# A two-layer decoder on eight cores: cross attention steps one fill later, with flag arithmetic, weights' pieces and a turn moved

### Which function is being tuned?

```python
q = (query @ Wq + bq).reshape(B, Nq, H, D).transpose(0, 2, 1, 3)      # H = 16, D = 8, Nq = 256
k = (key_value @ Wk + bk).reshape(B, Nkv, H, D).transpose(0, 2, 1, 3) # Nkv = 512
v = (key_value @ Wv + bv).reshape(B, Nkv, H, D).transpose(0, 2, 1, 3)
attn = jnp.einsum('bhqd,bhkd->bhqk', q, k) * scale
attn = jnp.clip(attn, -CLAMP, CLAMP)
attn = jax.nn.softmax(attn, axis=-1)
attn = jnp.where(jnp.any(jnp.isnan(attn)), jnp.asarray(1.0 / Nkv, attn.dtype), attn)
x = jnp.einsum('bhqk,bhkd->bqhd', attn, v).reshape(B, Nq, Cq)
return x @ Wo + bo
...
x = x + _L0_attn_ref(_layernorm(x, axis=-1), ...)
x = x + _L0_xattn_ref(_layernorm(x, axis=-1), ctx_768, ...)
x = x + _L0_ffn_ref(_layernorm(x, axis=-1), ...)      # weights alpha * sign(w), gelu
x = x + _L1_attn_ref(_layernorm(x, axis=-1), ...)     # hyperbolic: log map, attention, exp map
x = x + _L1_xattn_ref(_layernorm(x, axis=-1), ctx_768, ...)
x = x + _L1_ffn_ref(_layernorm(x, axis=-1), ...)      # silu(gate) * up
```

### Which lines change?

- The lead of the steps over the fills in c0 and c1 goes from 3 to 4. By the keys, the copy of a unit's maxima then falls between the two exponentials of a pair, where it stood behind the second.
- The turn of the third group of products in c0 and c1 goes from behind the last group's products to the middle of them.
- The Gram products: 8 in the tail of a0 as before, 25 instead of 47 ahead of c0's stacks, and 4 behind each of c0's first fills until they are used up; there they take the place of three unused matmuls. In c1 the unused ones go to bank 6 and on for one fill more. The copy of the Gram bank moves from ScalarE's query stage to the second copy of maxima in c0.
- The flag's arithmetic on VectorE moves from behind maximum 20 to behind maximum 31, the last.
- The four pieces of the first MLP's weights on GpSimd move from between the units to behind all of them.
- A square root of one column is added on ScalarE between a1's attention and its tail, a1's last turn of queries and keys goes from key 3.9 to 2.0003, and two unused matmuls ahead of the last MLP are dropped.

```diff
--- before.py
+++ after.py
@@ -56,8 +56,8 @@
 
 WARM = dict(a0=25, a1=18, c1=6)
 STACK_BANK = (1, 2, 3, 0)
-GRAMS = (8, 47)
-NORM_WARM = dict(f1=5, a1=10, c1=8, f2=8)
+GRAMS = (8, 25, 4)
+NORM_WARM = dict(f1=5, a1=10, c1=8, f2=6)
 PIECE = 256
 
 
@@ -99,7 +99,7 @@
     c.unit_steps = c.unit_heads // c.hps
     c.unit_fills = 6 if kind == "causal" else 4
     c.fills = c.units * c.unit_fills
-    c.lead = 6 if kind == "causal" else 3
+    c.lead = 6 if kind == "causal" else 4
     c.turn_lag = 0.6
 
     c.pool_splits = kind == "cross"
@@ -130,7 +130,7 @@
         first = c.spg * (g + 1)
         if c.kind == "cross":
             products += [(first + kt, g, (kt,)) for kt in range(c.key_tiles)]
-            turns.append((first + c.key_tiles + (3.5 if g == c.groups - 2 else 0), g))
+            turns.append((first + c.key_tiles + (1.5 if g == c.groups - 2 else 0), g))
         else:
             products.append((first, g, tuple(range(c.key_tiles))))
             turns.append((first + 1, g))
@@ -141,7 +141,7 @@
 
     at = [(float(f), ("fill", f)) for f in range(c.fills)]
     at += [(turn_key(c, i), ("max_turn", i)) for i in range(c.units)]
-    at += [(key, ("turns", g)) for g, key in enumerate((-2.0, -1.0, 1.9, 3.9)) if c.kind == "hyper"]
+    at += [(key, ("turns", g)) for g, key in enumerate((-2.0, -1.0, 1.9, 2.0003)) if c.kind == "hyper"]
     at += [(0.4 + 0.85 * (b - c.early), ("batch", b)) for b in range(c.early, c.batches)]
     at += [(step_key(c, t), ("step", t)) for t in range(c.steps)]
     products, turns = product_steps(c)
@@ -676,10 +676,12 @@
                         if c.kind == "cross" and i % 8 == 0:
                             pe.wait_ge(query[k]["ev"], i // 8 + 1)
                         score_fill(k, i, P if r == 0 else STACK).then_inc(A["s_mm"], 1)
-                        if k in ("c0", "c1") and r == 0 and i < c.unit_fills + c.lead:
+                        if k == "c0" and r == 0:
+                            grams_pe(GRAMS[0] + GRAMS[1] + GRAMS[2] * i, GRAMS[2])
+                        if k == "c1" and i < c.unit_fills + c.lead:
 
                             for _ in range(3):
-                                nc.tensor.matmul(bank(7)[:, 0:S], identb[:, :], mask_qk[:, 0:2, :].rearrange("p a b -> p (a b)"),
+                                nc.tensor.matmul(bank(6)[:, 0:S], identb[:, :], mask_qk[:, 0:2, :].rearrange("p a b -> p (a b)"),
                                                  start=True, stop=True)
                     elif what == "batch":
                         batch_pe(i, r)
@@ -941,7 +943,7 @@
             norm_pe("c0")
             pe.wait_ge(ini["rows"], 1)
             project_query("c0")
-            grams_pe(*GRAMS)
+            grams_pe(*GRAMS[:2])
             stacks_pe("c0")
             pe.wait_ge(prep["alpha_ev"], 2)
             attention_pe("c0")
@@ -1047,10 +1049,6 @@
                 for b, at in enumerate(STACK_BANK):
                     act.wait_ge(J["tp"], 4 * r + b + 1)
                     nc.scalar.activation(qc[:, b * 512:(b + 1) * 512], bank(at), ACT.Copy).then_inc(J["ev"], 1)
-                if k == "c0" and r == 0:
-                    act.wait_ge(flag_of["gram"], 1)
-                    nc.scalar.activation(diag[:, :, :].rearrange("p a n -> p (a n)"), bank(6)[:, 0:S], ACT.Copy)\
-                        .then_inc(flag_of["gram"], 1)
                 if r == 0:
                     nc.scalar.activation(eps_col[:, 3:4], eps_col[:, 0:1], ACT.Exp)
 
@@ -1094,6 +1092,10 @@
                 _, t0, g0, u0 = counts(k, r)
                 for what, i in act_order(c):
                     if what == "maxima":
+                        if k == "c0" and r == 0 and i == 1:
+                            act.wait_ge(flag_of["gram"], 1)
+                            nc.scalar.activation(diag[:, :, :].rearrange("p a n -> p (a n)"), bank(6)[:, 0:S], ACT.Copy)\
+                                .then_inc(flag_of["gram"], 1)
                         act.wait_ge(A["m_tp"], u0 + i + 1)
                         nc.scalar.activation(qc[:, i * S:(i + 1) * S], bank(7)[:, S:2 * S], ACT.Copy).then_inc(A["m_ev"], 1)
                     elif what == "exp":
@@ -1215,6 +1217,7 @@
             hyper_in_act()
             hyper_split_act()
             attention_act("a1")
+            nc.scalar.activation(eps_col[:, 3:4], eps_col[:, 0:1], ACT.Sqrt)
             tail_act("a1")
             hyper_out_act()
             norm_act("c1")
@@ -1392,7 +1395,7 @@
                         take_max(k, i).then_inc(A["s_max"], 1)
                         if k == "a0" and r == 0 and i == 13:
                             lambda_coef()
-                        if k == "c0" and i == 20:
+                        if k == "c0" and i == c.fills - 1:
                             flag_dve()
                         if (i + 1) % c.unit_fills == 0 and not c.pool_splits:
                             dve.wait_ge(A["s_max"], f0 + i + 1)
@@ -1785,8 +1788,6 @@
                     pool.wait_ge(A["s_max"], f0 + c.unit_fills * (u + 1))
                     split_pair_max(pool, nc.gpsimd, A, c, u, u0 + u + 1)
                     pool.wait_ge(A["m_split"], 4 * (u0 + u + 1))
-                    if k == "c0" and 1 <= u <= 4:
-                        binary_weights(u - 1)
 
             link(nc.gpsimd.memset(nat[:, :, :, :].rearrange("p j c s -> p (j c s)").bitcast(F32), 0.0))
             link(nc.gpsimd.memset(ks_a0[64:P, :].bitcast(F32), 0.0))
@@ -1811,6 +1812,8 @@
                 link(nc.gpsimd.tensor_tensor(t0, below, t0, ALU.subtract))
             pool.wait_ge(prep["alpha_ev"], 2)
             split_maxima("c0")
+            for i in range(2 * FH1 // PIECE):
+                binary_weights(i)
             pool.wait_ge(late_norm["xn"], TILES)
             blank_halves()
             signal(nc.gpsimd.memset(nat[:, 0, 0:QH, STACK:ROWS], 0.0), "fresh")
```

### What did one profiled run look like?

How to read it: one execution, slowest core, us unless ns; L and a number is a source line. 1 busy time by engine, 2 the same in 40 slices (tenths; PEclk the granted TensorE clock), 3 DMA queues, 4 the chain that set the end, 5 groups by cost and what they waited for, 6 DMA issues and landing times.

```text
span 219.3 us, 3997 instructions; the slowest of 8 cores (216.8 to 219.3 us)
## 1 busy us (share of the span) xinstructions
PE 178.6 (81%) x1501; PEld 103.5 (47%) x1501; DVE 119.1 (54%) x325; ACT 131.3 (60%) x206; POOL 80.8 (37%) x191
## 2 busy tenths in 40 slices
PE   7998998989679888598649977795559898987894
PEld 2475666758468433234235754333135444333653
DVE  0457897743553977854114557751666977731132
ACT  7576686557454677166355578883827476664441
POOL 7038887169930488311004001849300221210000
PEclk9999999999988999889966999999758999999579
DMA  6801000149937000000000000029100000000000
GB/s 143 253 23 12 8 1 7 48 95 224 230 82 205 0 3 0 0 3 0 7 7 3 0 0 1 0 75 134 10 0 3 1 0 1 3 0 3 0 0 24
DMA packets 7350, 8.84 MB, mean 40 GB/s; under 512 B 3452, under 2 KB 5116, under 8 KB 7324
## 3 DMA queue, kind: packets, MB, share of 16 engines
q1 hardware_dynamic: 6188, 5.76, 10.9%
q0 software_dynamic: 992, 2.36, 5.2%
q10 hardware_dynamic: 144, 0.39, 0.7%
HBM read 7.48 MB, written 0.98 MB: 39 GB/s over the span
## 4 chain that ended last, share of the span: by engine, by line
PE 61%; ACT 17%; DVE 16%; issue 5%; DVEq 0%
ACT probs L1107 10%; PE ps L647 9%; PE ps L610 7%; PE ps L583 4%; PE ps L931 4%; PE ps L469 3%; PE ps L753 3%; ACT qc L1098 2%; PE ps L793 2%; PE ps L876 2%; PE ps L682 2%; PE ps L799 2%; PE ps L598 2%; PE ps L621 2%; PE ps L527 1%
## 5 line engine op out<-in xcount | busy, mean ns | idle before, releaser
L1107 ACT ACTIVATE probs<-ps 128x1024 f32<-128x1024 f32 (+1 forms) x48 | 45.2, 952 | 28.8 <-PE ps L610 19.8
L1353 DVE TENSOR_REDUCE mx<-ps 128x1 f32<-128x512 f32 x64 | 40.5, 684 | 16.6 <-PE ps L583 16.6
L583 PE MATMUL ps<-ks_c,qc 128*128 128x512 bf16 x64 | 22.9, 394 | 3.7 <-DVE mx L1353 2.8
L610 PE MATMUL ps<-qc,ks_c 128*128 128x256 bf16 x128 | 19.8, 278 | 5.4 <-ACT qc L1098 5.4
L392 POOL CAST nat<-mx 128x4 bf16<-128x4 f32 x16 | 3.2, 201 | 51.9 <-DVE mx L1353 51.7
L647 PE MATMUL ps<-probs,v_c 128*32 128x256 f32 x256 | 19.7, 398 | 1.1 <-ACT probs L1107 1.1
L1369 DVE RECIPROCAL rden<-ps 128x8 f32<-128x8 f32 x20 | 4.1, 207 | 27.1 <-PE ps L753 27.0
L610 PEld LDWEIGHTS ps<-qc,ks_c 128*128 128x128 bf16 x128 | 11.2, 99 | 15.5 <-ACT qc L1098 8.6
L469 PE MATMUL ps<-mask_qk,identb 128*128 128x512 bf16 x55 | 17.8, 485 | 0.0
L1360 DVE TENSOR_REDUCE mx<-ps 128x2 f32<-128x512 f32 x16 | 11.0, 687 | 3.2 <-PE ps L600 2.4
L583 PEld LDWEIGHTS ps<-ks_c,qc 128*128 128x128 bf16 x64 | 5.6, 97 | 14.7 <-DVE mx L1353 12.1
(11 more groups left out here) (282 smaller groups left out, 393.9 us busy)
## 6 DMA issues: line engine op xcount, KB each, us to landing
chk<-ctx_all SPq DMA_DIRECT2D x1, 1344.0 KB, 17.1
ks_c<-parts_k_c POOLq DMA_DIRECT2D x8, 128.0 KB, 4.6
chk<-x_all SPq DMA_DIRECT2D x1, 1024.0 KB, 11.1
parts_k_c<-parts_ck POOLq DMA_DIRECT2D x2, 384.0 KB, 3.5
f2w<-w_f SPq DMA_DIRECT2D x1, 576.0 KB, 5.6
f1w<-w_f SPq DMA_DIRECT2D x1, 512.0 KB, 7.5
ks_c<-parts_k_c POOLq DMA_DIRECT2D x8, 64.0 KB, 6.0
wa<-w_a ACTq DMA_DIRECT2D x1, 384.0 KB, 5.8
```

What stands on the lines that cost most here:

```text
L583: return nc.tensor.matmul(o, pair_of(h)[base:base + n, qt * P:(qt + 1) * P], k_stack[k][base:base + n, h * SC:(h + 1) * SC], start=True, s ...
L610: last = nc.tensor.matmul(flat[:, kt * S:(kt + 1) * S], kk[:, t * SC + kt * P:t * SC + (kt + 1) * P], pair_of(t), start=True, stop=True)
L1107: nc.scalar.activation(o[:, :, 0:n], slot[:, :, 0:n], ACT.Exp, scale=SCALE, bias=eps_col[:, 2:3] if c.kind == "hyper" else 0.0).then_inc(A ...
L1353: return nc.vector.tensor_reduce(mx[:, f:f + 1], src, AX.X, ALU.max, negate=True)
```

### How fast was the old version?

| what | value |
|---|---|
| median of 3 runs | 221.37 us (221.06 to 221.81) |
| profiled execution, its own time | 221.13 us |
| its span, slowest of 8 cores (216.8 to 219.3) | 219.3 us |
| busy: TensorE, ScalarE, VectorE, GpSimd | 81%, 60%, 54%, 37% |
| granted clock in 65 to 75, 75 to 85, 85 to 95, 95 to 105 us | 0.88, 1.00, 0.83, 1.00 |
| granted clock in 170 to 200 us | 1.00 |
| c0, first step's scores to last products' end | 74.51 to 107.46 us |
| c1, the same | 172.22 to 201.28 us |
| c1, start of the last two turns of products | 201.28 and 202.29 us |
| ScalarE exponentials L1107, 48 without bias | 45.2 us, 952 ns each |
| VectorE row maxima L1353, 64 | 40.5 us, 684 ns each |
| TensorE idle before scores L610, put down to the maxima's copy L1098 | 5.4 us |

### Faster or slower?

New time over old: 0.9885, so faster.

The kernel after takes 219.24 us, the median of 20 runs (217.36 to 221.23), against 221.42 us for the kernel before, also of 20 runs. The ratio is 0.9885 with a 95% interval of 0.9865 to 0.9905, so it is about 2.5 us faster. (Some executions of every kernel fall into a slower state of the chip; the ratios leave these out, the medians do not.) The forecast was 213.9 us with a range of 210.8 to 217.6; the direction was right and the gain a third of the forecast one.

The account below looks back on a forecast made before the run. The cross attentions were taken as bound by a chain of waits round TensorE, ScalarE and VectorE, close in load. Seven terms summed to -9.0 us; with 1.5 taken off, this gave 213.9 us, range 210.8 to 217.6.

Parts of the forecast that it names:

- the flag's move: First cross attention: behind the last fill the flag still holds up normalisation and last maxima turn by about 2.4; -1.5 us.
- The pieces' move: First MLP's weight pieces move to a GpSimd that has time: 0 us.
- waits that come back: 1.5 us taken off the gain, for waits returning behind other engines and for a lower granted clock under denser work.
- the third group's turn: Both cross attentions: the 0.38 us turn between the last products, and its normalisation, save 1.0 each; -2.0 us.
- the early turn in the self attention: Self attention's earlier turn, priced with two fillers fewer: -0.5 us together.
- the square-root table: Square-root table: its load of 1.28 us leaves the chain; -1.3 us.
- the Gram products: Ahead of the query stacks: 25 left instead of 47, stacks start near 66.7 instead of 68.5; -1.7 us.
- two stretches whose low clock I had named: First cross attention: granted clock of 0.88 and 0.83 in two stretches, a reason for the 1.5 us taken off.
- The copy of maxima between the exponentials: Both cross attentions: scores run beside an exponential, part of 0.96 us per unit returns; -1.0 us each, -2.0.
- two unused matmuls fewer: Two fillers fewer, priced with the self attention's earlier turn: -0.5 us together.

Follow-up runs that it names:

- the flag set aside: Kernel after with the flag's arithmetic behind the second group's normalisation and TensorE's flag sums behind step 15 instead of 13: 217.69 us, ratio 0.9800 to the kernel before.

### Why the forecast gain of 7.5 us came out as 2.5

**The main cause: two moves that met again.** The change moves the flag's vector arithmetic in the first cross attention from behind maximum 20 to behind the last, 31, and GpSimd's pieces of the MLP weights from between the units to behind them. I gave the first -1.5 us and the second 0, each by itself. With the flag alone put back at 20 the kernel took 216.7 us, ratio 0.9747 to the kernel before, against 0.9885 with it at 31; from the first fill to the last normalisation it took 35.9 us instead of 38.6. So the flag's move costs 2.7 us where I had a gain of 1.5, and that is the step that failed. It is the largest effect that a run shows: without it the kernel would be 5.3 us faster than before instead of 2.5, and 216.7 us lies within the forecast range. The gain was to come out of the 3.9 us that the first cross attention takes longer than the second; that excess is 3.9 us after the change as well (38.6 and 34.7), and 1.1 us with the flag alone put back (35.9 and 34.8).

The pieces' move, which I put at nothing, is worth 3.6 us as long as the flag stays (220.3 us with both put back, 216.7 with the flag alone); with the flag moved as well it gives nothing that stands clear of the noise (218.2 us with the pieces put back, 219.2 in the change; the median core 215.6 and 215.3). Seen from the kernel with both put back, the flag's move alone is a gain (220.3 to 218.2 us), and both moves together give 1.1 us by the time (0.4 by the stretch, 1.5 by the median core), where the two terms together had 1.5. So the errors of the two terms are of opposite sign and cancel for the greater part; what the change gives away is 2.7 of the 3.6 us that the pieces' move gives by itself. The sum of the terms was 9.0 us, ahead of the 1.5 that I took off for waits that come back; of the 6.5 us that are missing from it some 4.5 lie in other terms: the third group's turn (2.0), the early turn in the self attention (1.2), the square-root table (0.85) and the Gram products (0.4).

The mechanism of the two moves has three parts. First, the length of the arithmetic: beside a piece, two vector operations on 128x1 elements took 0.67 and 0.77 us and ended with the GpSimd operation beside them; away from the pieces they took 0.22 each. The whole took 3.06 us and 2.1. The Trainium skill's page "SBUF — State Buffer", section "Who interferes with whom", has the rule: a VectorE instruction with two inputs in SBUF contends with a GpSimd instruction that reads SBUF, the ports that they share are an exclusive lock, and the order of issue decides who is blocked. The trace agrees with the first two: the operations end within 0.03 us of the GpSimd ones; the order can't be told from it, since one of them is recorded as starting 0.07 us behind the GpSimd operation and the other 0.03 us ahead. Second, the place: behind the last maximum the normalisation of the second group stands behind the flag, and TensorE's last turn of maxima behind that, so TensorE stopped for 2.8 us; behind maximum 20 and off the pieces it waited 0.7 us at a time. Third, the clock: behind stops of 1.8 to 2.8 us the granted clock fell to the level of 1.2 GHz on most cores, to 0.50 from 99 to 105 us on the slowest; on the one core that kept 1.00 the same stretch with the same stop took 37.2 us instead of 38.4 to 39.5. With the longest such wait at 0.7 us the stretch took 35.9 to 36.2 us on every core. So of the 2.7 us some 1.3 are the stop itself (37.2 against 35.9) and 1.4 the low clock behind it.

I had foreseen that the normalisation waits for the flag, and put it at 2.4 us (3.06 measured). What I missed is that the old cost of 3.9 us may have held a part that the pieces made (with the rest of the change in place they cost 3.6 us beside the flag at its old place; in the kernel before no run moves them alone), that the pieces went to the flag's new place, and that the clock falls behind the new stop as it did behind the old one. Of the two stretches whose low clock I had named for the first cross attention, only the one behind the stop lies in its fills; from 70 us, the start of the fills, to 90 us the clock was 1.00.

**The copy of maxima between the exponentials: the size came out, the limit did not.** I gave it -2.0 us in the two attentions. With the steps' lead over the fills put back at 3, and the copy so behind the second exponential, the kernel took 222.0 us, and the two stretches were 0.7 and 1.3 us longer, 2.0 together. TensorE's wait for the copy, 3.0 us in the second cross attention, disappears, and 1.2 us of waits for GpSimd's split of the maxima come up in its place. I had set the work of TensorE and VectorE, 3.3 us per unit, as what would limit the stage then; instead a loop through fill, maximum, GpSimd's split and turn took 7.14 us for two units, 3.6 each.

**Gram products: right on the core that I read, 0.4 too large for the middle one.** -1.7 forecast, -1.3 measured from the query's projection to the first fill. On the core of the rows it fell from 6.3 to 4.7 us, by 1.6. By core the gain runs from 0.1 to 1.6 us: where it was 0.1, the query stacks had begun 0.2 us behind VectorE's last part of the query already before the change. No run put this part back alone.

**The third group's turn between the last products: -2.0 forecast, nothing measured.** From the end of the last exponential to the last normalisation the first cross attention took 3.91 us before and 3.95 after, and the second 3.92 and 3.94. The chain of the second, of the kernel before and of the kernel after (start us, us, what):

```profile
199.34 1.93 PE ps L647 x32
201.28 0.38 PE ps L753 x2
...
201.92 0.23 DVE o_all L1383
...
202.29 0.42 PE ps L753 x2
```

```profile
197.14 1.03 ACT probs L1109
...
198.22 1.07 PE ps L647 x16
199.29 0.37 PE ps L755 x2
199.66 1.05 PE ps L647 x16
...
200.72 0.40 ACT av_sb L1127
...
201.16 0.46 PE ps L755 x2
```

The turn's 0.37 us only moved from behind the products to between them, since TensorE is what is busy there. The normalisation of 0.6 us did leave the chain, but ScalarE's copy of the last products, 0.40 us, had been hidden beside it and the turn and now stands bare, and products and turns are 0.2 us longer. I had subtracted both pieces without asking what ran beside them. No run put this part back alone; it rests on the two traces.

**Square-root table: -1.3 forecast, -0.45 measured.** The load of 1.28 us is gone from between the square and the root, but VectorE's sum of the squares had run beside it (0.43 and 0.18 us) and is now what the root waits for:

```profile
154.66 0.39 ACT sq L1165
...
155.15 0.43 DVE tok L1527
...
155.60 0.18 DVE tok L1528
...
155.80 0.21 ACT tok L1169
```

From the square's end to the root it is 0.75 us after and 1.32 before. No run put this part back alone either. The Trainium skill's page "ScalarE: Activation LUTs", section "What ACT_TABLE_LOAD costs", gives 1283 ns for the load and some 1380 more for a drain. The trace agrees with the first number; the root began 0.01 us behind the load here, so only the load was there to be won.

**The earlier turn in the self attention: a gain forecast, a cost of 0.7 us measured.** I gave it -0.5 us together with two unused matmuls fewer ahead of the last MLP. With the turn alone put back, the stage took 23.5 us instead of 24.2. Before the change TensorE waited there 0.6 us for VectorE's copies of the turn before it and 0.8 us for exponentials ahead of products; with the early turn it waits 0.9 and 1.7 us. The two fillers fewer made no difference in the median of the cores up to the last MLP (7.40 and 7.42 us).

**The slowest core.** Times are those of the slowest of eight cores: in the kernel after that core spent 4.67 us in the row transfer of the first self attention's maxima and began the first cross attention 1.6 us later than the median core. The runs with the self attention's turn put back and with the flag set aside were 1 to 2 us faster than their stages let expect; their median cores, 0.8 and 0.2 us under the kernel after's, are close to what the stages give. Why the slowest core stood less far behind there is not known, so differences of about 1 us between times are read from the stages and the median core.

### What carries over to other kernels?

Ahead of a move, list what runs beside the piece at its old and at its new place, for a vector operation on GpSimd above all: two moves that each look free can meet, and here that cost 2.7 us out of 5.3. Terms of a sum that touch the same place are priced together, with both moved and with either one. A stop of TensorE is priced with the clock of the stretch behind it: here 1.3 us for the stop and 1.4 for the clock. When something leaves the chain, subtract only the distance down to the next longest path, which is read from what had been running beside it.

### What did the runs show of the hardware that I had not expected?

A vector operation with two inputs of one element per partition took 0.22 us alone, and up to 0.77 beside a GpSimd operation of 0.72 us that had started 0.03 us after it by the trace (97.23 and 97.26) and ended 0.02 us before it.

The granted clock differed between cores that ran the same program with the same stop: in the kernel after, one of eight kept 1.00 from 86 to 106 us behind a stop of 2.8 us, six had 0.91 and one 0.83. In the kernel before, also with a stop of 2.8 us, three kept 1.00, and with both the flag and the pieces put back, with a stop of 1.9 us, four did. In the run with the flag put back at 20, whose longest wait for VectorE was 0.7 us, seven had 1.00 and one 0.99 there.
